# Norm and projection of a two-layer transformer kernel: two stages one after the other, or one stage batch by batch

### Which function is being tuned?

```python
xn = _layernorm(x, axis=-1)                      # x: (2, 2048, 256)
# attention of layer 0, on xn
Q = jax.nn.relu(x @ Wq + bq)
K = jax.nn.relu(x @ Wk + bk)
V = jax.nn.relu(x @ Wv + bv)
key_mask = jnp.sign(jnp.abs(jnp.sum(x, axis=-1)))
...
# feed-forward of layer 0, on xn
scores0 = x[:, 0, :] @ Wr + br
_, idx = jax.lax.top_k(scores0, k)               # k = 2 experts of each batch
h = jnp.einsum('bsd,bkde->bkse', x, W1g) + b1g[:, :, None, :]
h = jax.nn.gelu(h, approximate=False)
o = jnp.einsum('bkse,bkef->bksf', h, W2g) + b2g[:, :, None, :]
return jnp.sum(o, axis=1) / k
```

### Which lines change?

Both functions become one, `norm_and_project`. It norms the first batch's sums, variance and root, and the first eight tiles; the rest of the norm is placed between the pieces of the eight chunks' work, by the two tables `AFTER_VALUES` and `AFTER_OUTPUT` (tiles by chunk) and by the order of VectorE's program. Chunks go through the first batch and then the second; TensorE turns the normed tiles straight from SBUF, and the expert scores come from the first turned column. The remainder of the quotient lies in PSUM. The centring of all tiles, the second half of the turned chunk, the middle bf16 part, and the ReLU of the values go from VectorE to ScalarE; all squares are on VectorE. The last bf16 part of queries and keys is subtracted after the chunk's other work on VectorE, ahead of the evictions of the feed-forward output. Buffers of queries and keys are four instead of two. The first lines of the diff that follow are buffers and tables; then SyncE, GpSimd, TensorE, ScalarE and VectorE.

```diff
-def norm_exact(nc, x_dram, xn_dram, mask_dram, kbias_dram, load_ahead, B, T, C, ctx):
...
-def project_and_ffn(nc, xn_dram, w, shared, qs_dram, ks_dram, vs_dram, ffn_dram, B, T, C, HEADS, HV, ctx):
+def norm_and_project(nc, x_dram, xn_dram, mask_dram, kbias_dram, w, shared, load_ahead, qs_dram, ks_dram, vs_dram, ffn_dram, B, T, C, HEADS,
+                     HV, ctx):
...
+    half = [slice(b * HT, b * HT + HT) for b in range(B)]
+    quarters = [[slice(b * HT + i * HT // 2, b * HT + (i + 1) * HT // 2) for i in range(2)] for b in range(B)]
...
+    sq = sb("ln_sq", [P, HT, C])
...
-    qf = sb("b_qf", [P, 2, CH])
-    r = sb("b_r", [P, 2, CH])
-    parts = sb("b_parts", [P, 2, 3, CH], BF16)
+    qf = sb("b_qf", [P, 4, CH])
+    r = sb("b_r", [P, 4, CH])
+    parts = sb("b_parts", [P, 4, 3, CH], BF16)
...
+    pr = ps("ln_rem", [P, 2, C])
...
+    AFTER_VALUES = {0: (8,), 2: (14,), 3: (18, 20), 4: (24, 26), 5: (30,)}
+    AFTER_OUTPUT = {0: (10,), 1: (12,), 2: (16,), 3: (22,), 4: (28,)}
...
+            def load_experts(b):
+                sp.wait_ge(idx_ok, b + 1)
                 for s in range(SLOTS):
                     e = sp.value_load(idx[0:1, b, s:s + 1], min_val=0, max_val=E - 1)
                     n = b * SLOTS + s
-                    sp.dma_start(w1[:, n], w["W1"][bass.ds(e, 1)].rearrange("o (k p) n -> p (o k) n", p=P)).then_inc(exp_in, 16)
-                    sp.dma_start(w2[:, n], w["W2"][bass.ds(e, 1)].rearrange("o (k p) n -> p (o k) n", p=P)).then_inc(exp_in, 16)
...
+            store_normed(0)
+            for c in range(N):
+                if c % NB == 0:
+                    load_experts(c // NB)
+                if c + 1 < N:
+                    store_normed(c + 1)
+                store(c)
+            sp.wait_ge(mask_ok, 1)
...
+            def low(t0):
+                for t in (t0, t0 + 1):
+                    pool.wait_ge(nhi_ok, t + 1)
+                    nc.gpsimd.tensor_tensor(lo[:, t % 4, :], q0[:, t % 4, :], hi[:, t % 4, :], ALU.subtract).then_inc(nlo_ok, 1)
...
+            def turn(n):
+                wait(pe, xT_ok, 2 * n)
+                for t in range(TT):
+                    pe.wait_ge(xn_ok, n * TT + t + 1)
+                    for k in range(K):
+                        mm = nc.tensor.transpose(pT[:, k, t * P:(t + 1) * P], x[:, n * TT + t, k * P:(k + 1) * P], ident[:])
+                mm.then_inc(t_ok, 1)
...
+            def gate(c):
+                b = c // NB
                 for k in range(K):
-                    mm = nc.tensor.matmul(pg[0:1, b, :], x0[:, k, b:b + 1], wr[:, k, :], start=(k == 0), stop=(k == K - 1))
-            mm.then_inc(gate_ok, 1)
...
+            def products(c):
+                s, b = c % 2, c // NB
+                pe.wait_ge(xT_ok, 2 * c + 2)
+                if c % NB == 0:
+                    gate(c)
...
-                pe.wait_ge(exp_in, 16 * 4 * B * SLOTS)
+                pe.wait_ge(exp_in[b], 16 * 4 * SLOTS)
...
+            turn(0)
+            pe.wait_ge(w_in, 16 * 8)
+            for c in range(N):
+                products(c)
+                if c + 1 < N:
+                    turn(c + 1)
+                output(c)
+            pe.wait_ge(mask_ok, 1)
+            nc.tensor.transpose(pg[0:NT, 0:P], st[:, MASK, :], ident[:]).then_inc(turned, 1)
...
+            def quotient(t0):
+                for t in (t0, t0 + 1):
+                    act.wait_ge(root_ok, t // HT + 1)
+                    wait(act, xn_ok, t - 3)
+                    nc.scalar.activation(q0[:, t % 4, :], c_[:, t, :], ACT.Copy, scale=st[:, REC, t:t + 1]).then_inc(quot_ok, 1)
+            def take_turned(n):
+                act.wait_ge(t_ok, n + 1)
+                for k in range(K):
+                    nc.scalar.copy(xT[:, n % 2, k, :], pT[:, k, :]).then_inc(xT_ok, 1)
+            def take(c):
+                for i in range(4):
...
+            def hidden(c):
+                b = c // NB
+                act.wait_ge(exp_in[b], 16 * 4 * SLOTS)
+                for i in range(4):
+                    act.wait_ge(pq_ok, c * 8 + (4 + i + 1))
+                    n = b * SLOTS + i // 2
+                    nc.scalar.activation(hT[:, i // 2, i % 2, :], pq[:, i % 2, :], ACT.Gelu,
+                                         bias=b1[:, n, i % 2:i % 2 + 1]).then_inc(hT_ok, 1)
+                    act.wait_ge(r_ok, c * 4 + (i + 1))
+                    nc.scalar.copy(parts[:, i, 1, :], r[:, i, :]).then_inc(mid_ok, 1)
...
+            def take_values(c):
+                if c == 0:
+                    act.wait_ge(va_set, 1)
+                wait(act, va_out, c * (16 * NQ))
+                for i in range(2):
+                    act.wait_ge(vb_ok, c * 2 + (i + 1))
+                    nc.scalar.activation(va[:, 2 * i:2 * i + 2, :, 0:D], vb[:, i].rearrange("p t (h d) -> p t h d", d=D),
+                                         ACT.Relu).then_inc(va_ok, 1)
...
+            centre(0)
+            centre(1)
+            root(0)
+            for t0 in (0, 2, 4, 6):
+                quotient(t0)
+                if t0 == 4:
...
+            for c in range(N):
+                take(c)
+                for t0 in AFTER_VALUES.get(c, ()):
+                    quotient(t0)
+                hidden(c)
+                if c + 1 < N:
+                    take_turned(c + 1)
+                take_values(c)
+                if c == 1:
+                    root(1)
+                for t0 in AFTER_OUTPUT.get(c, ()):
+                    quotient(t0)
...
+            def squares(b):
+                dve.wait_ge(centred, (b + 1) * HT)
+                step(tt(sq[:], c_[:, half[b], :], c_[:, half[b], :], ALU.mult))
+            def variances(b):
+                of = [slice(i * HT // 2, (i + 1) * HT // 2) for i in range(2)]
+                square_sums(nc, sums, [(acc[:, q], sq[:, o], st[:, SUM, q]) for q, o in zip(quarters[b], of)])
+                ts(st[:, VAR, half[b]], st[:, SUM, half[b]], 1.0 / C, 1e-5, ALU.mult, ALU.add).then_inc(var_ok, 1)
...
+            def quotient(t0):
+                pair = [(i, t0 + i, (t0 + i) % 4) for i in range(2)]
+                for i, t, b in pair:
+                    dve.wait_ge(quot_ok, t + 1)
+                    ts(hi[:, b, :].bitcast(I32), q0[:, b, :].bitcast(I32), -4096, None,
+                       ALU.bitwise_and).then_inc(nhi_ok, 1)
+                for i, t, b in pair:
+                    dve.wait_ge(nhi_ok, t + 1)
+                    wait(dve, xn_ok, t - 1)
+                    lanes(i, stt, pr[:, i, :], hi[:, b, :], st[:, NSH, t:t + 1], c_[:, t, :], ALU.mult, ALU.add)
+                for i, t, b in pair:
+                    lanes(i, stt, pr[:, i, :], hi[:, b, :], st[:, NSL, t:t + 1], pr[:, i, :], ALU.mult, ALU.add)
+                for i, t, b in pair:
+                    dve.wait_ge(nlo_ok, t + 1)
+                for root in (NSH, NSL):
+                    for i, t, b in pair:
+                        lanes(i, stt, pr[:, i, :], lo[:, b, :], st[:, root, t:t + 1], pr[:, i, :], ALU.mult, ALU.add)
+                for i, t, b in pair:
+                    lanes.join(i)
+                    stt(x[:, t, :], pr[:, i, :], st[:, REC, t:t + 1], q0[:, b, :], ALU.mult, ALU.add).then_inc(xn_ok, 1)
+            def zero_sums(b):
+                dve.wait_ge(xn_ok, (b + 1) * HT)
+                row_sums(nc, sums, [(acc[:, q], x[:, q, :], st[:, ZS, q]) for q in quarters[b]])
...
+            def split(c):
                 for i in range(4):
                     dve.wait_ge(hi_ok, c * 4 + (i + 1))
-                    nc.vector.tensor_tensor(r[:, i % 2, :], qf[:, i % 2, :], parts[:, i % 2, 0, :],
-                                            ALU.subtract).then_inc(r_ok, 1)
-                    dve.wait_ge(r_ok, c * 4 + (i + 1))
-                    nc.vector.tensor_copy(parts[:, i % 2, 1, :], r[:, i % 2, :]).then_inc(mid_ok, 1)
+                    wait(dve, parts_ok, (c - 1) * 4 + i + 1 if c else 0)
...
+                    tt(r[:, i, :], qf[:, i, :], parts[:, i, 0, :], ALU.subtract).then_inc(r_ok, 1)
...
+            def last_part(c):
+                for i in range(4):
                     dve.wait_ge(mid_ok, c * 4 + (i + 1))
-                    nc.vector.tensor_tensor(parts[:, i % 2, 2, :], r[:, i % 2, :], parts[:, i % 2, 1, :],
-                                            ALU.subtract).then_inc(parts_ok, 1)
-                wait(dve, va_out, c * (16 * NQ))
+                    tt(parts[:, i, 2, :], r[:, i, :], parts[:, i, 1, :], ALU.subtract).then_inc(parts_ok, 1)
+            def biased(c):
+                wait(dve, va_ok, c * 2)
                 for i in range(2):
                     dve.wait_ge(pv_ok, c * 4 + (i + 1))
-                    nc.vector.tensor_tensor(vb[:, i], pv[:, i],
-                                            bv[:].unsqueeze(1).to_broadcast([P, 2, C]), ALU.add).then_inc(vb_ok, 1)
-                    dve.wait_ge(vb_ok, c * 2 + (i + 1))
```

(268 more changed lines are left out.)

69 lines of the change are left out of this document (16 added, 53 removed).

### What does the profiler show before the change?

The page is one execution under the profiler, slowest core; times in us unless marked ns, Lnnn a source line. Parts: engine busy times, 40 slices in busy tenths (PEclk is TensorE's granted clock), DMA queues, the critical chain, the costliest instruction groups (busy, mean ns, idle before and its releaser), DMA issues. The chain is left out here.

```text
span 2431.7 us, 36664 instructions
## 1 busy us (share of the span) xinstructions
PE 1924.9 (79%) x12991; PEld 1024.1 (42%) x12991; DVE 1624.0 (67%) x3949; ACT 967.5 (40%) x1831; POOL 487.3 (20%) x555
## 2 busy tenths in 40 slices
PE   0009996989999999999999915876868688999985
PEld 0006662133333333333333203554548565888843
DVE  8974446978788787878786049836755597344456
ACT  1103331056666666666666811224533254322200
POOL 1220002100000000000000013101127687566600
PEclk9999997589999999999999966889989799999998
DMA  2126656730202020111100055300022533555575
GB/s 85 35 73 219 220 183 204 252 95 1 80 1 80 3 78 18 62 34 47 55 26 10 1 170 185 121 35 1 1 84 107 202 126 112 162 167 168 179 264 190
DMA packets 170580, 251.29 MB, mean 103 GB/s; under 512 B 18946, under 2 KB 140674, under 8 KB 168738
## 3 DMA queue, kind: packets, MB, share of 16 engines
q1 hardware_dynamic: 137666, 171.20, 22.4%
q0 software_dynamic: 20064, 65.16, 7.2%
q10 hardware_dynamic: 12672, 12.58, 1.5%
HBM read 124.49 MB, written 124.01 MB: 102 GB/s over the span
## 5 line engine op out<-in xcount | busy, mean ns | idle before, releaser
L942 ACT ACTIVATE c_prob<-c_pst 128x512 f32<-128x512 f32 (+1 forms) x1152 | 585.6, 578 | 431.4 <-PE c_pst L897 225.1
L971 DVE TENSOR_REDUCE c_mx<-c_pf 128x1 f32<-128x512 f32 x768 | 498.7, 684 | 45.0 <-PE c_pf L872 43.1
L872 PE MATMUL c_pf<-c_ka,c_qa 97*128 97x512 bf16 (+3 forms) x1280 | 444.1, 375 | 59.8 <-DVE c_mx L971 25.2
L897 PE MATMUL c_pst<-c_qa,c_ka 100*128 100x512 bf16 (+3 forms) x1280 | 417.9, 352 | 15.2 <-ACT c_prob L942 5.4
L913 PE MATMUL c_po<-c_prob,c_vh 128*32 128x512 f32 (+3 forms) x2560 | 290.1, 539 | 0.0
L968 DVE CUSTOM_DVE_ANT_0 c_spare<-c_pf,c_cut 128x128 f32<-128x128 f32 (+3 forms) x512 | 240.6, 483 | 66.7 <-PE c_pf L872 66.1
L872 PEld LDWEIGHTS c_pf<-c_ka,c_qa 97*128 97x128 bf16 x1280 | 124.0, 98 | 305.8 <-DVE c_mx L971 166.2
L897 PEld LDWEIGHTS c_pst<-c_qa,c_ka 100*128 100x128 bf16 x1280 | 123.3, 97 | 285.3 <-ACT c_prob L942 208.1
L857 POOL DMA_DIRECT2D s_att<-c_att x8 | 4.3, 536 | 929.1 <-DVE c_att L1005 929.1
L1648 POOL DMA_INDIRECT s_parts<-x_yr,x_tags x144 | 139.4, 968 | 86.9 <-DVE x_yr L2326 64.1
L2214 PE MATMUL x_ps<-x_gu,x_xs 128*128 x576 | 137.3, 381 | 0.0
(11 more groups left out here) (341 smaller groups left out, 3030.8 us busy)
## 6 DMA issues: line engine op xcount, KB each, us to landing
s_slots<-c_zero POOLq DMA_DIRECT2D x6, 3264.0 KB, 12.6
x_xr<-s_slots SPq DMA_DIRECT2D x72, 272.0 KB, 2.8
x_rows<-s_parts SPq DMA_DIRECT2D x8, 2048.0 KB, 8.9
c_qa<-s_qs SPq DMA_DIRECT2D x32, 384.0 KB
c_ka<-s_ks SPq DMA_DIRECT2D x32, 384.0 KB
s_vs<-b_va SPq DMA_DIRECT2D x32, 256.0 KB, 3.5
c_vh<-s_vs SPq DMA_DIRECT2D x8, 1024.0 KB, 13.6
s_qs<-b_parts SPq DMA_DIRECT2D x16, 384.0 KB, 3.1
```

The source lines that it names most:

```text
L872: nc.tensor.matmul(pf[:, i % NF, 0:kn], qa[0:R0, s, hh, qt * P:(qt + 1) * P], ka[0:R0, s, hh, k0:k0 + kn], start=True, stop=True).then_inc ...
L897: mm = nc.tensor.matmul(pst[:, u % NS, at:at + qn], ka[0:R1, s, hh, kt * P:(kt + 1) * P], qa[0:R1, s, hh, qb * QB + q0:qb * QB + q0 + qn], ...
L942: nc.scalar.activation(prob[:, g % NP, hh, 0:w], pst[:, u % NS, 0:w], ACT.Exp).then_inc(exp_ok, 1)
L971: nc.vector.tensor_reduce(mx[:, fh, qt, part:part + 1], pf[:, a % NF, 0:kn], AX.X, ALU.max).then_inc(max_ok, 1)
```

### How fast was the old version?

| what | us |
|---|---|
| median of 3 runs | 2441.15 (2427.26 to 2442.28) |
| profiled execution, its own time | 2433.81 |
| span of its trace | 2431.7 |
| TensorE (PE) busy | 1924.9 (79% of the span) |
| VectorE (DVE) busy | 1624.0 (67%) |
| ScalarE (ACT) busy | 967.5 (40%) |
| GpSimd (POOL) busy | 487.3 (20%) |

### Faster or slower?

| what | before | after |
|---|---|---|
| median, us (8 runs each) | 2437.36 (2427.26 to 2442.28) | 2331.81 (2327.09 to 2332.98) |
| span of the trace, us | 2431.7 | 2329.9 |
| PE busy, us | 1924.9 | 1924.7 |
| DVE busy, us | 1624.0 | 1594.6 |
| ACT busy, us | 967.5 | 1004.2 |

The account below looks back on a forecast made before the run. VectorE was taken to bound the norm and TensorE the projection, run one after the other. Starting TensorE 121 us earlier, less 22 us (order 10, weights 8, stores 4), gains about 100 us: 2341 us, range 2315 to 2372.

Parts of the forecast that it names:

- The first product near 60 us: Start of the projection: TensorE's first product comes near 60 us, 121 us earlier, once four tiles are normed.
- VectorE nearly fits: First five projection chunks: VectorE has some 24 us of work in each, against TensorE's 25.6 us.
- About 10 us lost to strict order in the chunks: Projection chunks: strict order of the norm work moved onto VectorE there costs about 10 us in all.
- 8 us for the second batch's expert weights: After chunk 3 is stored: the second batch's expert weights are asked for only then, some 8 us of stall.
- 4 us for the last stores: End of the projection: the last stores leave later, costing some 4 us.
- 25.6 us a chunk: Projection, TensorE's time per chunk: seven chunks between 181.1 and 360.6 us in the profile before, 25.6 us each.
- The half clock in the projection: Slower case: half clock falls into the projection, five chunks at 50 us add 122 us, about 2465 us; slower given 0.02.
- The sum, 121 us less 22 us: Whole kernel: 121 us from the earlier first product less 22 us of losses, a net gain of about 100 us.

### Why was the prediction right, and where a term was off?

The main cause of the measured outcome, 2437.36 to 2331.81 us, is that TensorE no longer waits for the whole norm. Before, its first product of the projection stood at 181.13 us, behind VectorE's norm of all 32 tiles; after, it stands at 59.76 us, and VectorE does the rest of the norm beside the projection. With all of the norm put back ahead of the first chunk, and everything else left as changed, the kernel took 2409.1 us, 77.3 us more. Up to 5.4 us of that are the first chunk's, where ScalarE's first eviction then waited for a bias that VectorE scaled behind the last quotient. The overlap is thus worth 72 to 77 us, some seven tenths of the gain of 105.6 us.

The rest, at least 25 us, does not need the overlap: without it, the kernel was still at 0.9897 of the time of before. The traces show where most of it sits. Before, 29.5 us lie between the end of the quotients (the sum after them begins at 155.44 us) and ScalarE's first eviction at 184.92 us: the mask's sums of 11 us, the end of one stage, the read-back, the turn and the first products. With the stages joined, but the norm kept in front, the last quotient ends at 152.1 us and the first eviction comes at 152.32 us, since the first chunk has already been turned and the mask's sums lie in the last chunks. That is 32.6 us earlier, and 24.3 us of it are left when the attention stage starts (365.8 us against 390.08). What the single parts of the join are worth, no run separates.

- **The first product near 60 us** was predicted by adding rows: sums to 24 us, squares 4.4, one variance 12, one root 6, two quotient pairs 11, the turn 3. It came at 59.76 us. The tiny adds that had taken 7.75 us, during 7.02 us of squares on GpSimd, took 0.97 us in the kernel after, where GpSimd has no squares. A pair of quotients takes 5.3 us as before, although its remainder now lies in PSUM.
- **VectorE nearly fits** was right, and closely so: 22.6 to 24.8 us of work in the second to fifth chunks against an undisturbed 25.14. With three kinds of evictions moved back from ScalarE it had 25.3 to 26.9 us in the second to fourth, and the kernel took 2344.9 us.
- **About 10 us lost to strict order in the chunks** was over-estimated. Leaving out the fifth, the first seven chunks took 1.0 us more than before, all together. VectorE's late work hardly delays TensorE within a chunk, as long as the parts of queries and keys leave in time. That condition is real: with the last bf16 part subtracted behind the output's evictions the kernel took 2357.8 us, 26.0 us more, because the buffers came free late: ScalarE waited 45.5 us for the stores instead of 6.5, and TensorE 9.1 us for ScalarE's evictions. The prediction didn't see that the place of that subtraction matters.
- **8 us for the second batch's expert weights** was nearly right: TensorE waited 8.6 us, and the chunk took 10.6 us more, since TensorE went on at a lower granted clock. Two delays stand ahead of the loads: VectorE had chosen the experts at 171.3 us, 6.4 us into the chunk, behind a pair of quotients, and the queue was issuing stores of the fourth chunk until 174.6 us. With all of the norm put in front the choice was made 1.1 us into the chunk, the weights were asked for 8 us earlier in it, and the wait was 0.4 us.
- **4 us for the last stores** was too little: the stage's end is 7.2 us longer. The queue issues twelve stores of parts, four of values, the output, the mask and the bias one after another, and the parts now come at the end of the chunk: in the last one the mask's sums (to 269.3 us) stand ahead of them on VectorE, and their first store is issued at 270.09 us, 19.3 us after the chunk's first product instead of 5.2. The mask and the bias were stored in the norm stage before. No run moved the sums or these stores.
- **25.6 us a chunk** was an average that held the slow first one, 28.50 us before and 28.30 after; the undisturbed pace is 25.14 us.
- **The half clock in the projection**, the way to a slower kernel, did not come. The granted clock was 1.00 in all chunks but the fifth (0.90), up to TensorE's last product in the last chunk. The half level set in at the end of the projection again: the clock was 1.00 from 270 to 276 us and 0.50 from 280 us on, where before it was 1.00 up to 390 us and 0.51 from 390 to 400 us.

The sum, 121 us less 22 us, met 121.4 less 18.8: the loss in the chunks was over-estimated by 9 us, the weights and the last stores under-estimated by 6 us together. That the loss came within 3.2 us of the forecast is therefore in part luck. The predicted 2341 us was 9 us above the measured median, and 4 us of that lie in the base: the median of before is 2437.36 us in the longer series, not 2441.15.

### What carries over to other kernels?

Where one engine idles through a stage that another engine bounds, start its work with the first tiles that are ready, and compare the second engine's moved work per chunk with the first one's time per chunk; here 24 us against 25 us fitted, and 3.3 us a chunk more cost 13.1 us. Work that looks off the path may still release a buffer: before placing an operation late, follow its result through the store to the next write of the same buffer. A load that hangs on a late decision (here the choice of experts) is worth placing ahead of stores in its queue: behind them, its wait landed on TensorE. That placement is a conclusion from the trace; no run tried it.
